# A recurrence between two expert layers: routing the second layer group by group, with rows scattered by expert and the first full tiles started early

### Which function is being tuned?

```python
def ffn(x):                                   # x: 4096 x 128, E = 8 experts, F = 512
    router_probs = softmax(x @ Wr)
    expert_idx = argmax(router_probs)
    p_max = max(router_probs)
    outs_e = gelu(x @ W1[e] + b1[e]) @ W2[e] + b2[e]     # exact gelu
    return p_max * outs_e[expert_idx]

def attn(x):
    xa, z = split(x @ in_w.T + in_b)
    xc = silu(depthwise_conv(xa, 4 taps) + conv_b)
    B, C = xc @ B_w.T + B_b, xc @ C_w.T + C_b            # 32 states
    for t in range(512):
        s = clip(s * A + B[t] * xc[t], -10, 10)          # s: 8 x 128 x 32
        y[t] = sum(C[t] * s)
    h = (y * silu(z)) @ out_w.T + out_b + x
    return layernorm(h) * ln_w + ln_b

x = x + 0.5 * ffn(layernorm(x))
x = x + attn(layernorm(x))
x = x + 0.5 * ffn(layernorm(x))
```

### Which lines change?

- `route` and `finish_attention` are no longer run for the second expert layer. A `Ranker` ranks the tokens of one time group at a time: 15 small VectorE instructions, one exponential and two products per group, with running totals per expert. Groups 0 and 1 are ranked inside the recurrence (one small instruction after each step), groups 2 and 3 behind it.
- The normalized row, the row to be added to, the gate and the token's number stand side by side in one row of 258 numbers. GpSimd scatters the rows of a group into a DRAM region with 33 tiles of space per expert; groups 0 and 1 inside the recurrence, two tiles at a time. Gathers in the recurrence are split as 2, 3 and 3 instead of 4 and 4.
- Three tables (16, 16 and 14 small instructions) say which region tile and which expert each of the 39 places has: places 0 to 8 are full tiles known after two groups, 9 to 16 after three, 17 to 38 at the end. Seven spare tiles and eight expert ends are filled with padding rows, whose token number is out of bounds.
- Behind the recurrence, `tail` mixes the closing of the last group with the expert tiles. SyncE loads rows by plain DMAs, up to eight ahead; for places 0 to 16 it also copies the weights by DMA, for 17 to 38 VectorE does. Only 644 numbers per partition are copied, and the second product reads its weights in the table through a register. Results have 14 buffers and two PSUM banks; GpSimd scatters them to the output by the token numbers in the rows.

The blank lines are dropped.

```diff
-TROW = (D, 2 * D + 1)
+GATE_AT, TOKEN_AT, ROW = 2 * D, 2 * D + 1, 2 * D + 2
+RANKS = NT + 1
+SPARE = USED - NT
+SETS = ((0, 9), (9, 17), (17, USED))
+RANK_OPS, TABLE_OPS = 15, 16
+RANKED = [RANK_OPS, 2 * RANK_OPS, 3 * RANK_OPS + TABLE_OPS, 4 * RANK_OPS + 2 * TABLE_OPS]
+TABLED = [2 * RANK_OPS + TABLE_OPS, 3 * RANK_OPS + 2 * TABLE_OPS, 4 * RANK_OPS + 3 * TABLE_OPS]
...
-        T.xn = sb("xn", [P, NT, D])
+        T.row = sb("row", [P, NT, ROW])
+        T.xn, T.x = T.row[:, :, 0:D], T.row[:, :, D:2 * D]
...
+        T.region = dram("region", [(RANKS * E + SPARE) * P, ROW])
         T.ffn_out = dram("ffn_out", [USED * P, D])
...
-        route(nc, T, "r1_", T.logits[:], scatter=True)
-        experts(nc, T, "e1_", 1, out.rearrange("b l d -> (b l) d"))
+        tail(nc, T, out.rearrange("b l d -> (b l) d"))
     return nc
...
+    def rank(self, dve, g, op, scores, inner, totals, counts_ready, scores_ready):
+        chain, T = self.chain, self.T
+        first = RANKED[g] - RANK_OPS
+        dve.wait_ge(chain, first + op) if first + op else None
+        over_e = lambda t: spread(t, [[1, GT], [0, E]])
+        best = self.p_best if g < 2 else self.best[:]
+        if op == 0:
+            dve.wait_ge(*scores_ready)
+            made = dve.tensor_reduce(best, scores, AX.X, ALU.max)
+        elif op == 1:
+            made = dve.tensor_tensor(self.shifted[:], scores, over_e(best), ALU.subtract)
+        elif op == 2:
+            made = dve.scalar_tensor_tensor(self.weighed[:], self.shifted[:], 0.0, spread(self.p_rank_e, [[0, GT], [1, E]]),
+                                            ALU.is_equal, ALU.mult)
+        elif op == 3:
+            made = dve.tensor_reduce(best, self.weighed[:], AX.X, ALU.max)
+        elif op == 4:
+            made = dve.tensor_tensor(self.pick[:].rearrange("p e j -> p j e"), self.weighed[:], over_e(best), ALU.is_equal)
+        elif op == 5:
+            dve.wait_ge(*counts_ready)
+            made = dve.tensor_tensor_scan(self.upto[:].rearrange("p e j -> p (e j)"), self.carry[:].rearrange("p e j -> p (e j)"), totals, 0.0, ALU.mult, ALU.add)
+        elif op == 6:
+            made = dve.tensor_tensor(self.base[:, g + 1, :], self.base[:, g, :], self.upto[:, :, GT - 1], ALU.add)
+        elif op == 7:
+            made = dve.tensor_tensor(self.p_upto, self.upto[:].rearrange("p e j -> p (e j)"), inner, ALU.add)
+        elif op == 8:
+            made = dve.tensor_tensor(self.p_upto, self.p_upto, spread(self.base[:, g, :], [[1, E], [0, GT]]), ALU.add)
+        elif op == 9:
+            made = dve.tensor_tensor(self.placed[:].rearrange("p e j -> p (e j)"), self.p_upto, self.pick[:].rearrange("p e j -> p (e j)"), ALU.mult)
+        elif op == 10:
+            made = dve.tensor_reduce(self.best[:], self.placed[:].rearrange("p e j -> p j e"), AX.X, ALU.add)
+        elif op == 11:
+            made = dve.tensor_copy(self.to[:, g, :], self.best[:])
+        elif op == 12:
+            dve.wait_ge(self.exps_made, g + 1)
+            made = dve.tensor_reduce(self.total[:], self.exps[:], AX.X, ALU.add)
+        elif op == 13:
+            made = dve.reciprocal(self.total[:], self.total[:])
+        else:
+            made = dve.tensor_scalar(T.row[:, TIME_GROUPS[g], GATE_AT], self.total[:], 0.5, None, ALU.mult)
+        made.then_inc(chain, 1)
...
+    def take_exps(self, act, g):
+        act.wait_ge(self.chain, RANKED[g] - RANK_OPS + 2)
+        act.activation(self.exps[:], self.shifted[:], ACT.Exp).then_inc(self.exps_made, 1)
...
+    def scatter(self, pool, g, landed, tiles):
+        for n in tiles:
+            j = TIME_GROUPS[g].start + n * (L // P)
+            pool.indirect_dma_start(self.T.region, bass.IndirectOffsetOnAxis(ap=self.to[:, g, n:n + 1], axis=0), self.T.row[:, j, :],
+                                    None).then_inc(landed, 16)
...
+    def table(self, dve, n, op):
+        T, chain = self.T, self.chain
+        first = TABLED[n] - TABLE_OPS
+        lo, hi = SETS[n]
...
+            made = dve.tensor_tensor(self.new[:], self.p_have, taken[:, 0:E], ALU.subtract)
+        elif op == 4:
+            made = dve.tensor_tensor_scan(self.p_ends, T.ones[:, 0:E], self.new[:], 0.0, ALU.mult, ALU.add)
+        elif op == 5:
...
+                def scatter(k, n):
+                    g = k // 4 - 2
+                    if k % 4 == 2:
+                        pool.wait_ge(N.normed, GT * (g + 1))
+                        pool.wait_ge(T.ranker.chain, RANKED[g])
+                    T.ranker.scatter(pool, g, T.scattered[0], range(n, n + 2))
...
                         gate(k - 1)
+                    if k % 4 == 2 and k >= 10:
+                        scatter(k, 0)
+                    if k % 4 == 3 and k >= 11:
+                        scatter(k, 4)
+                    if k % 4 == 3 and k < 11:
+                        R.gather(pool, k // 4 + 2, range(2))
                     if k + 1 < NCH:
                         spread_b(k + 1)
                     if k % 4 == 3 and k < 11:
-                        R.gather(pool, k // 4 + 2, (0,))
+                        R.gather(pool, k // 4 + 2, range(2, 5))
                     if k % 4 == 2 and k >= 6:
                         finish_x(k // 4 - 1)
                     if k + 1 < NCH:
                         spread_c(k + 1)
                     if k % 4 == 3 and k < 11:
-                        R.gather(pool, k // 4 + 2, (1,))
+                        R.gather(pool, k // 4 + 2, range(5, GT))
                         R.add(pool, k // 4 + 2)
+                    if k % 4 == 2 and k >= 10:
+                        scatter(k, 2)
+                    if k % 4 == 3 and k >= 11:
+                        if k == NCH - 1:
+                            pool.wait_ge(steps, 4 * (L - 6))
+                        scatter(k, 6)
                     if k == 0:
                         pool.wait_ge(first.transposed, 2)
...
-                rows = T.tokens[1].rearrange("(j p) d -> p j d", p=P)
-                for g in range(GROUPS - 1):
-                    sp.wait_ge(N.normed, GT * (g + 1))
-                    sp.dma_start(rows[:, TIME_GROUPS[g], 0:D], T.xn[:, TIME_GROUPS[g], :]).then_inc(T.tokens_out[1], 16)
-                    sp.dma_start(rows[:, TIME_GROUPS[g], D:2 * D], T.x[:, TIME_GROUPS[g], :]).then_inc(T.tokens_out[1], 16)
+                for used in T.x_in:
+                    sp.sem_clear(used)
+                sp.sem_clear(T.tables_in)
...
+                        for lo, hi, start in ((0, 5, (4 * g + 8) * CH + 12), (5, RANK_OPS, (4 * g + 9) * CH + 7)):
+                            if lo <= t - start + lo < hi:
+                                T.ranker.rank(dve, g, t - start + lo, T.logits[:], T.ranker.counted[:, 0:E * GT], T.ranker.counted[:, E * GT:],
+                                              (side_taken, side_no["counts", g] + 1), (side_taken, side_no["logits", g] + 1))
+                    start = 14 * CH + 8
+                    if 0 <= t - start < TABLE_OPS:
+                        T.ranker.table(dve, 0, t - start)
                 dve.tensor_copy(decay_bank[:, 0:HALVES * D], T.a_table[:].rearrange("p h d -> p (h d)")).then_inc(decay_placed, 1)
+                dve.wait_ge(T.ranker.const_made, T.ranker.CONSTANTS)
+                dve.tensor_copy(T.ranker.p_rank_e, T.ranker.rank_e[:]).then_inc(decay_placed, 1)
...
+        table = T.tables[:].rearrange("p e w -> p (e w)")
+        turn, up, down = T.bank[0], T.bank[2:4], (T.bank[4], T.bank[1])
+        halves, scores = (T.bank[7], T.bank[1]), T.bank[5]
+        y_bank = T.bank[1]
...
-                    for j in tiles[4 * half:4 * half + 4]:
...
+                def turn_in(i):
+                    pe.wait_ge(loaded[i % AHEAD], in_place(i))
+                    if i >= 1:
+                        pe.wait_ge(xt_made, i)
+                    pe.transpose(turn[:, 0:P], rows[i % OUTS][:, 0:D], T.ident[:]).then_inc(turned, 1)
+                def go_up(i):
+                    pe.wait_ge(xt_made, i + 1)
+                    if i >= EARLY:
+                        pe.wait_ge(w_made, i - EARLY + 1)
+                    if i >= 2:
+                        pe.wait_ge(h_made, i - 1)
+                    for c in range(FC):
+                        last = pe.matmul(up[i % 2][:, c * P:(c + 1) * P], weights[i % AHEAD][:, c * P:(c + 1) * P],
+                                         xt[i % XT][:], start=True, stop=True)
+                    last.then_inc(up_made, 1)
+                def go_down(i):
+                    e = pe.value_load(T.tile_expert[0:1, i:i + 1], min_val=0, max_val=E - 1)
+                    pe.wait_ge(h_made, i + 1)
+                    if i == 1:
+                        pe.wait_ge(h_added, 2)
+                    if i >= 2:
+                        pe.wait_ge(out_made, i - 1)
+                    for c in range(FC):
+                        last = pe.matmul(down[i % 2][:, 0:D], hidden[i % 2][:, c, :], table[:, bass.ds(e * WROW + W2_AT + c * D, D)],
```

(197 more changed lines are left out.)

383 lines of the change are left out of this document (252 added, 131 removed).

### What did one profiled run look like?

How to read it: one execution, slowest core, us unless ns; L and a number is a source line. 1 busy time by engine, 2 the same in 40 slices (tenths; PEclk the granted TensorE clock), 3 DMA queues, 4 the chain that set the end, 5 groups by cost and what they waited for, 6 DMA issues and landing times. The chain is left out here.

```text
span 765.3 us, 17192 instructions
## 1 busy us (share of the span) xinstructions
PE 680.0 (89%) x5813; PEld 517.5 (68%) x5813; DVE 619.8 (81%) x2787; ACT 277.9 (36%) x973; POOL 304.3 (40%) x340
## 2 busy tenths in 40 slices
PE   8966999569999999999999999999999867787774
PEld 7956999446666667666666666666565756786763
DVE  6494676228999999999999999999999568575652
ACT  3313566233232115634333634313251341443442
POOL 0037760374342172234452432213140002777775
PEclk7576999789899999999999999999896796799998
DMA  9802331110000010000140000400000421322221
GB/s 279 212 2 49 84 76 46 41 35 1 2 1 2 2 28 2 2 2 2 40 46 1 2 1 2 57 1 2 1 2 1 57 55 2 84 63 68 73 70 28
DMA packets 40423, 29.16 MB, mean 38 GB/s; under 512 B 9037, under 2 KB 36401, under 8 KB 40336
## 3 DMA queue, kind: packets, MB, share of 16 engines
q1 hardware_dynamic: 34464, 16.13, 9.5%
q0 software_dynamic: 5392, 11.90, 6.2%
q10 hardware_dynamic: 480, 0.04, 0.1%
HBM read 17.08 MB, written 11.42 MB: 37 GB/s over the span
## 5 line engine op out<-in xcount | busy, mean ns | idle before, releaser
L1344 DVE CUSTOM_DVE_ANT_0 sc_state<-sc_scaled,bank 128x128 f32<-128x128 f32 x1024 | 246.5, 282 | 16.2 <-PE bank L1008 15.1
L1336 DVE TENSOR_TENSOR sc_scaled<-sc_state,bank 128x128 f32<-128x128 f32 x1024 | 243.9, 279 | 0.0
L1008 PE MATMUL bank<-sc_xd,sc_wb 32*128 32x256 f32 x1024 | 182.7, 416 | 5.0 <-DVE sc_state L1344 4.6
L1008 PEld LDWEIGHTS bank<-sc_xd,sc_wb 32*128 32x128 f32 x1024 | 109.7, 190 | 68.8 <-issue 44.3
L649 ACT ACTIVATE e_hidden<-bank,e_weights 128x128 f32<-128x128 f32 x312 | 89.0, 368 | 94.0 <-PE bank L615 92.9
L706 POOL DMA_INDIRECT e_rows<-tokens,take_from x78 | 84.1, 1078 | 36.2 <-issue 19.2
L664 DVE COPY e_weights<-tables 128x1156 f32 x78 | 62.4, 800 | 34.5 <-issue 34.5
L1023 PE MATMUL bank<-sc_state,sc_cm 128*32 128x128 f32 x2048 | 85.5, 286 | 1.4 <-DVE sc_state L1344 1.4
L615 PE MATMUL bank<-e_xt,e_weights 128*128 128x128 f32 x624 | 85.9, 283 | 0.0
L624 PE MATMUL bank<-e_weights,e_hidden 128*128 128x128 f32 x624 | 83.0, 276 | 0.7 <-ACT e_hidden L649 0.7
L1006 PE MATMUL bank<-in_t,ident 128*128 128x256 f32 x256 | 82.4, 405 | 1.3 <-issue 0.8
(11 more groups left out here) (243 smaller groups left out, 811.9 us busy)
## 6 DMA issues: line engine op xcount, KB each, us to landing
tokens<-xn SPq DMA_DIRECT2D x8, 512.0 KB, 6.7
ffn_out<-e_outs SPq DMA_DIRECT2D x39, 64.0 KB, 1.5
x<-L_attn_x SPq DMA_DIRECT2D x4, 512.0 KB, 6.4
tables<-L_ffn_W SPq DMA_DIRECT2D x1, 2048.0 KB, 8.7
tables<-L_ffn_W SPq DMA_DIRECT2D x8, 256.0 KB, 7.4
tokens<-x SPq DMA_DIRECT2D x4, 512.0 KB
e_rows<-tokens,take_from POOLq DMA_INDIRECT x78, 2.8
out<-e_outs,give_to POOLq DMA_INDIRECT x39, 2.5
```

Of the source, the lines that this page charges most:

```text
L1008: last = pe.matmul(u_bank[pair % 4][:, h * 256:(h + 1) * 256], wb[rows, m, h, a, :], xd[rows, m, :, :].rearrange("p i d -> p (i d)"), star ...
L1336: dve.tensor_tensor(scaled[:, h, :], state[:, old, h, :], decay[:, h, :], ALU.mult).then_inc(steps, 1)
L1344: dve._custom_dve(ADD_CLIP, out=state[:, new, h, :], in0=scaled[:, h, :], in1=u_bank[pair % 4][:, at:at + D], s0=10.0, s1=-10.0).then_inc( ...
```

### What were the times without the change?

| what | value |
|---|---|
| time, median of 3 runs | 766.59 us (764.53 to 770.1) |
| profiled execution | time 767.29 us, span 765.3 us |
| PE, DVE, ACT, POOL busy, share of the span | 89%, 81%, 36%, 40% |
| the last state update (L1344) starts | 602.3 us |
| first and last gather-fed transpose of the second expert layer (L607) | 653.7 and 748.0 us |
| indirect DMA from issue to landing, medians | 2.8 us (rows in), 2.5 us (results out) |

### What was predicted before the run?

GpSimd's gathers and scatters bounded the second expert layer; TensorE should take over. From 602.5 us at the last state update, plus 8, 44, 70 and 8: 732 us, less perhaps 4 for tiles further ahead: 728 us, 80% range 710 to 748.

### What happened to the run time?

The edit saved 3.9% of the run time.

The kernel takes 738.13 us (median; 733.55 to 741.29) against 767.48 us before: 0.9614 of the time, 95% interval 0.9587 to 0.9642. That is 29 us less, inside the forecast range and 10 us above the forecast of 728 us.

The account below looks back on a forecast made before the run.

Parts of the forecast that it names:

- the first half of the argument: Second expert layer: GpSimd's alternating gathers and scatters set the pace; with the scatter alone, 1.4 us, TensorE should set it.
- 2.8 us per tile before: Second expert layer before the change: one gather and one scatter cost GpSimd about 2.2 us plus twice 0.3 us of issue.
- Recurrence, forecast 8 us longer: Inside the recurrence: 46 small instructions of 0.17 us and more on busy VectorE, partly hidden, add about 8 us.
- Closing with nine or ten early tiles woven in, forecast 44 us: Behind the recurrence: VectorE's some 100 small dependent instructions, norms and ranks, with early tiles woven in, take 44 us.
- 30 more tiles at 2.35 us, forecast 70 us: Second expert layer after the closing: 30 tiles at TensorE's pace, with handovers and the register-addressed second product, take 70 us.
- the 2.1 us that the forecast started from: TensorE's time per tile before: busy 72.2 us of 95 for about 34 tiles at nearly full clock.
- Four us off for tiles that run further ahead: Early tiles behind the recurrence: some may run further ahead than the sum has it, taking off perhaps 4 us.
- 8 us for the last result: End of the kernel, behind the 30 tiles: 8 us for the last result.
- The way to a slower kernel: GpSimd scatters delay recurrence inputs (30 us more), VectorE's mixture sets 2.9 us per tile: about 775 us; slower, chance 0.04.

### Why was the prediction right, and where its sum was off?

The main cause of the measured outcome is the pace of the tiles in the second expert layer. Before, GpSimd issued a gather and a scatter for each tile, 1.07 and 1.10 us with 0.3 us of issue each, and waited only 2.4 us for results, and the transposes of rows came 2.48 us apart (653.7 to 748.0 us) with TensorE busy in 75 of 95 us. With the gathers replaced by plain loads on SyncE of as many rows, taken in the order in which they lie and not by expert, and nothing else changed, they came 1.88 us apart, TensorE was busy in 70.6 of 71.5 us, and the kernel took 737.8 us: as much gain as the whole change (738.1 us). That kernel leaves out the sorting of the rows, for which the changed kernel pays elsewhere. With gathers put back on GpSimd for 22 of the 39 tiles (of rows that are not the tiles' own), the changed kernel took 751.5 us, 13.4 us more. The Trainium skill, page "Perfetto Trace Analysis", section "DMA Instruction — SWDGE (GPSIMD)", says that the profiled interval of such a DMA is the writing of its descriptors and not the movement of data. The trace agrees: the scatters' slices are 0.98 us long and their results land 2.8 us (median) after the issue, so what counted here was GpSimd's own time.

So the first half of the argument was right: GpSimd set the pace, one of its two DMAs goes, and TensorE takes over. Its 2.8 us per tile before was a little high: the gathers in the chain of waits are 2.6 us apart (684.27, 686.87 and 689.53 us), and 2.48 us is the mean with the first ones, which ran ahead of any scatter. The steps of the sum, which comes to 732.5 us and was given as 732, against the profiled execution with its span of 733.3 us:

- **Recurrence, forecast 8 us longer.** It took 435.4 us (169.9 to 605.3) against 428.0 us (174.3 to 602.3). In these two traces VectorE waited 13.6 and 15.1 us for TensorE. Net of such waits, two kernels without the added small instructions had 412.0 and 412.9 us, and five with them 419.8 to 424.0 us: 7 to 12 us more. The step holds as a cost. But the recurrence also began 4.4 us earlier in this trace, which no experiment explains, so the last update came only 3.0 us later, 5.2 us before the forecast's 610.5 us. In the four other kernels with the ranking in the recurrence it came at 610.4 to 614.4 us.
- **Closing with nine or ten early tiles woven in, forecast 44 us.** This term was mis-sized: it took 53.7 us (605.3 to 659.0), and eight results were out, the ninth 0.8 us later. Two causes show. First, 4.3 us are TensorE's clock, which the sum did not have: from the last update to the first transpose it was granted 0.55 of full speed, so nearly always the lower of its levels, 1.2 GHz, and took 11.3 us, and with the padding moved into the recurrence the same work took 7.0 us at full clock and the whole term 48.6 us. Second, the early tiles stretch VectorE's in-order chain: with the tiles put behind the closing, the closing alone took 37.7 us in two kernels, both at full clock at its start, so like against like the stretch is 10.9 us. The gap of 16 us in the changed kernel is this and the clock. What the early tiles buy was measured with the padding in the recurrence: from the eighth result to the last took 60.2 us (661.5 to 721.7), and without early tiles the first transpose to the last result took 83.7 us (652.1 to 735.8). That is 23.5 us less for eight results: 8.8 us from the first transpose to the first result (660.9 us), and 14.7 us for seven more at 1.9 us each and for waits, 3.9 us in all, for copied weights.
- **30 more tiles at 2.35 us, forecast 70 us.** Right in sum (659.0 to 727.3 us, 68.3 us for the last 31 results) but for two misses that nearly cancel, which is luck. The pace was 1.96 us: the second product with its weights read in the table through a register took 0.89 us, as long as the first, and VectorE was busy only 27.6 of 41.2 us. The kernel before had shown this pace in its first expert layer, whose 39 transposes came 1.90 us apart (62.2 to 134.4 us), and the 2.1 us that the forecast started from counted 34 tiles in a window whose 601 products, at 17 a tile, are 35. And a wait of 7.4 us was not in the sum at all: eight paddings with register addresses stood in SyncE's queue (8.9 us) in front of the load that TensorE needed at 670.7 us. With the padding moved into the recurrence that wait was 1.5 us, now for GpSimd's last scatter of rows to land, and the time fell by 7.4 us, to 730.7 us. That the two numbers are the same is in part chance, since the clock and the recurrence differed too.
- **Four us off for tiles that run further ahead.** There was none of it: TensorE waited 12.0 us in all for VectorE to copy the transposed rows of a tile, most likely because the copy stands behind the closing's instructions in VectorE's order.
- **8 us for the last result.** 6.0 us (727.3 to 733.3).

The forecast said 728 us with a range of 710 to 748 us; 738.1 us is 10 us above it. The terms give 5 of them: the closing 9.7 us too long and the missing 4 us, against 5.2 us in which the last update came early, 1.7 us for the tiles and 2 us at the end. The rest is that the time is 1.7 us longer than the span, and that the profiled execution was 3.1 us faster than the median. So the number is near in part because errors of both signs met. The way to a slower kernel, scatters that hold up the recurrence's inputs, didn't come: the whole recurrence grew by 7.4 us.

What the rest of the change brought is the lesson. Moving the ranking into the recurrence took it off the end but cost 7 to 12 us there. Putting the tiles behind the closing cost 5.7 us in the changed kernel, and 12.6 us once the padding was out of SyncE's queue behind the recurrence. The difference between the two is not all SyncE's: at the start of its closing the changed kernel's trace has the 4.3 us of low clock, and the two kernels without early tiles have not. Against the kernel before with plain loads only, the changed kernel has 4.5 us less behind the last state update (128.0 and 132.5 us), and its longer recurrence works against that: its last update came 1.8 us later in this trace (605.3 and 603.5 us), and 7 to 11 us later in its four variants. That the full change equals the plain loads is measured; how the rest splits into gain and loss is worked out from one trace of each kernel, and rests on differences of a few us.

### What carries over to other kernels?

When an engine that only issues DMAs sets the pace, take one of its two DMAs per tile away first, and measure that alone before building an overlap: here it was worth as much as the large change, in a kernel that leaves out the sorting of the rows, which the large change has to pay for. Work woven into an in-order engine's chain of small dependent instructions makes the chain longer: here it gave back 10.9 of the 23.5 us that it saved, so count both sides. And put DMAs that depend on nothing late into an idle stretch, not into the queue in front of the load that is waited for. Here the padding depended on the last counts; writing five tiles of padding per expert ahead of the rows made it independent, and is right only where every expert has 256 to 895 tokens, as here.

### What did the runs show of the hardware that had not been expected?

SyncE is no free issuer when addresses come from registers. A padding with one register address took 1.1 us of its queue (8.91 us for eight), and the loads of rows alone, also with one, came 1.2 us apart (676.08 to 679.63 us). In the kernel before with plain loads, whose addresses are fixed, loads of 128 rows of 257 numbers came 0.5 us apart (seven in 3.18 us). A tile's two loads, rows and weights, took 2.45 us. The timelines of SyncE in the kernel after, in the kernel before with plain loads, and in the kernel with the padding in the recurrence and the tiles behind the closing (three rows):

```profile
664.66 8.91 SPq L1879 DMA_DIRECT2D region<-pad  x8
676.08 3.88 SPq L1865 DMA_DIRECT2D ta_rows<-region  x4
```

```profile
649.92 3.18 SPq L739 DMA_DIRECT2D e_rows<-tokens  x7
```

```profile
617.54 0.38 SPq L1864 DMA_DIRECT2D ta_rows<-region  x1
618.65 0.57 SPq L1867 DMA_DIRECT2D ta_weights<-tables  x1
619.99 0.36 SPq L1864 DMA_DIRECT2D ta_rows<-region  x1
```

That is slower than TensorE's 1.9 us per tile, so weights by DMA for every tile would, as an estimate, have made SyncE the next limit. The Trainium skill, page "Perfetto Trace Analysis", section "What "DMA-bound" means", names the issuing engine's queue as a bound of its own beside the DMA engines. The trace agrees that the queue was the bound: between 665 and 675 us TensorE was busy only 5.7 us while the DMA engines' share was 0.55. The same section knows such a bound by a track of the issuing engine that is solid DMA slices, and here the trace differs: of the 1.1 us of a padding its DMA slice is 0.33 to 0.38 us (L1879), and the reading of the address (L1878) takes most of the rest.

The time of the recurrence varied by several us between kernels with the same instructions in it (435.4 to 443.0 us in five of them), with waits of VectorE for TensorE between 13.6 and 20.6 us. The granted clock between 550 and 600 us was 0.72 to 0.83 of full speed in all of them, a mixture of 2.4 and 1.2 GHz, although TensorE had been busy for 48 to 50 of every 50 us from 250 us on before it fell. Where the low stretch fell moved time between the recurrence and the closing: 4.3 us of it lay in the closing of the changed kernel and none in that of three of its variants.
